# Value projection of a vision tower in tiles of 128 tokens across the groups, with the wait for its stores moved into attention

## The diff under test

A tile of values is now 128 tokens instead of 96, so that there are nine tiles over all 1152 tokens, which may cross the border of two groups. Tiles 0 and 1 are done after the first group's transposes, 2 and 3 after the second's, none after the third's; four of the six accumulations of tiles 4 and 5 are issued on TensorE after the last group's second token layer and ahead of its transposes, the rest after them. Those four use the banks 4, 5, 0 and 1. VectorE empties two of the four before it splits the last group's turned tokens. The turned tokens are split straight into the buffers of all tokens, and GpSimd's copies are gone. The loops over the groups on TensorE and VectorE are unrolled. The wait for the stores is no longer at the end of the first block: SyncE waits for them ahead of its first load of values in attention, and VectorE ahead of its first work on scores.

```diff
+TV = 128
+NTV = N // TV
+V_AFTER = [[0, 1], [2, 3], [], [4, 5, 6, 7, 8]]
+V_BANKS = [4 + i % 2 for i in range(12)] + [(4, 5, 0, 1)[i % 4] for i in range(3 * NTV - 12)]
+V_EARLY = 4
+V_FILL = 2
...
-            bvs = sb("bvs", [T, QKV])
+            bvs = sb("bvs", [TV, QKV])
             hT = sb("hT", [128, KH, G])
-            x2gh = sb("x2gh", [DM, G], F32R)
-            x2gl = sb("x2gl", [DM, G], F32R)
-            x2gs = sb("x2gs", [128, G], F32R)
...
-                sp.dma_start(bvs[:, :], bv.partition_broadcast(T)).then_inc(s_smalld, 16)
+                sp.dma_start(bvs[:, :], bv.partition_broadcast(TV)).then_inc(s_smalld, 16)
...
+                def stores(tiles):
+                    for n in tiles:
+                        sp.wait_ge(s_vsb, 3 * n + 3)
+                        sp.dma_start(v_dram[ds(n * TV, TV), :], vtok[:, n % NT, :]).then_inc(s_vout[n % NT], 16)
...
-                stores(2)
-                stores(3)
-                for t in range(NT):
-                    sp.wait_ge(s_vout[t], 16 * NG)
+                stores(V_AFTER[3])
...
-                    copies(g)
...
-                def turn_and_v(g):
+                def turned(g):
...
-                    for t in range(NT):
-                        for c in range(3):
-                            i = 3 * t + c
-                            wait(pe, s_vsb, g * 9 + (i - 1 if i else 0))
-                            o = B[4 + i % 2][0:T, :]
...
+                def values(i0, i1):
+                    for i in range(i0, i1):
+                        n, c = divmod(i, 3)
+                        g = ((n + 1) * TV - 1) // G
+                        pe.wait_ge(s_x2a, g * 2 + 2)
+                        pe.wait_ge(s_x2d, g * 2 + 2)
+                        if V_BANKS[i] in V_BANKS[0:i]:
+                            pe.wait_ge(s_vsb, i - V_BANKS[0:i][::-1].index(V_BANKS[i]))
+                        cs, ts = slice(c * 512, (c + 1) * 512), slice(n * TV, (n + 1) * TV)
+                        in_parts(pe, B[V_BANKS[i]][:, :], (x2h[:, ts], x2l[:, ts], x2s[:, ts]),
+                                 (wvh[:, cs], wvl[:, cs], wvhh[:, cs], wvrl[:, cs]), True, True).then_inc(s_v, 1)
...
-                turn_and_v(0)
-                with pe.Fori(1, NG - 1) as g:
-                    tok2(g)
-                    tok1(g + 1)
-                    turn_and_v(g)
-                tok2(NG - 1)
-                turn_and_v(NG - 1)
+                turned(0)
+                values(0, 6)
+                tok2(1)
+                tok1(2)
+                turned(1)
+                values(6, 12)
+                tok2(2)
+                tok1(3)
+                turned(2)
+                tok2(3)
+                values(12, 12 + V_EARLY)
+                turned(3)
+                values(12 + V_EARLY, 3 * NTV)
...
-                    wait(act, s_x2T, g * 3)
-                    act.activation(x2gh[:, :], B[2][:, 0:G], ACT.Copy).then_inc(s_x2a, 1)
-                    act.activation(x2gs[DR:128, :], B[3][DR:128, 0:G], ACT.Copy).then_inc(s_x2a, 1)
+                    act.activation(x2h[:, ds(g * G, G)], B[2][:, 0:G], ACT.Copy).then_inc(s_x2a, 1)
+                    act.activation(x2s[DR:128, ds(g * G, G)], B[3][DR:128, 0:G], ACT.Copy).then_inc(s_x2a, 1)
...
+                    gs, tiles = slice(g * G, (g + 1) * G), V_AFTER[g]
+                    first, last = (3 * tiles[0], 3 * tiles[-1] + 3) if tiles else (0, 0)
+                    fill = V_FILL if g == NG - 1 else 0
+                    values(first, first + fill)
                     dve.wait_ge(s_x2a, g * 2 + 1)
...
+                    values(first + fill, last)
                     link.end()
 
-                group(0)
-                with dve.Fori(1, NG) as g:
+                def values(i0, i1):
+                    for i in range(i0, i1):
+                        n, c = divmod(i, 3)
+                        if c == 0:
+                            wait(dve, s_vout[n % NT], n // NT * 16)
+                        cs = slice(c * 512, (c + 1) * 512)
+                        dve.wait_ge(s_v, i + 1)
+                        dve.tensor_tensor(vtok[:, n % NT, cs], B[V_BANKS[i]][:, :], bvs[:, cs],
+                                          ALU.add).then_inc(s_vsb, 1)
+
+                for g in range(NG):
                     group(g)
...
+                for t in range(NT):
+                    sp.wait_ge(s_vout[t], NTV // NT * 16)
                 load_v(0)
...
+                    if g == 0:
+                        for t in range(NT):
+                            dve.wait_ge(s_vout[t], NTV // NT * 16)
                     for b in range(AHEAD):
                         centre(g, b)
```

More of the change, by code:

```diff
@@ L306, in vit_moe_kernel @@
             s_x2d = sem("s_x2d")
-            s_x2T = sem("s_x2T")
             s_v = sem("s_v")
@@ L347, in _ @@
                 sp.dma_start(gr[:, 0:E], gateT[DM:D, :]).then_inc(s_watt, 16)
-                def stores(g):
-                    for t in range(NT):
-                        sp.wait_ge(s_vsb, g * 9 + 3 * t + 3)
-                        sp.dma_start(v_dram[ds(g * G + t * T, T), :], vtok[0:T, t, :]).then_inc(s_vout[t], 16)
-                stores(0)
+                def stores(tiles):
+                    for n in tiles:
+                        sp.wait_ge(s_vsb, 3 * n + 3)
+                        sp.dma_start(v_dram[ds(n * TV, TV), :], vtok[:, n % NT, :]).then_inc(s_vout[n % NT], 16)
+                stores(V_AFTER[0])
                 sp.wait_ge(s_xl, 4)
@@ L358, in _ @@
                 load_raw(sp, 2)
-                stores(1)
+                stores(V_AFTER[1])
                 load_raw(sp, 3)
-                stores(2)
-                stores(3)
-                for t in range(NT):
-                    sp.wait_ge(s_vout[t], 16 * NG)
+                stores(V_AFTER[3])
                 sp.wait_ge(s_watt, 4 * 16)
@@ L375, in _ @@
                                    pattern=[[-1, 128]], channel_multiplier=1).then_inc(s_id, 1)
[L377 to L381, removed]
                 def x_low(g):
@@ L437, in turn_and_v @@
                     ins.then_inc(s_x2ps, 1)
-                    pe.wait_ge(s_x2a, g * 2 + 2)
-                    pe.wait_ge(s_x2d, g * 2 + 2)
-                    for t in range(NT):
-                        for c in range(3):
-                            i = 3 * t + c
-                            wait(pe, s_vsb, g * 9 + (i - 1 if i else 0))
-                            o = B[4 + i % 2][0:T, :]
[L445 to L448, removed]
+                def values(i0, i1):
[9 more added lines that the diff above has]
+                                 (wvh[:, cs], wvl[:, cs], wvhh[:, cs], wvrl[:, cs]), True, True).then_inc(s_v, 1)
                 tok1(0)
@@ L547, in group @@
                                ln, g, s_var, s_std, s_xtok, spare)
-                    if isinstance(g, int):
+                    if g == 0:
                         dve.wait_ge(s_vhi, 1)
@@ L553, in group @@
                                           ALU.subtract).then_inc(s_vlo, 1)
+                    gs, tiles = slice(g * G, (g + 1) * G), V_AFTER[g]
+                    first, last = (3 * tiles[0], 3 * tiles[-1] + 3) if tiles else (0, 0)
+                    fill = V_FILL if g == NG - 1 else 0
+                    values(first, first + fill)
                     dve.wait_ge(s_x2a, g * 2 + 1)
-                    dve.tensor_tensor(x2gl[:, :], B[2][:, 0:G], x2gh[:, :].bitcast(F32),
+                    dve.tensor_tensor(x2l[:, gs], B[2][:, 0:G], x2h[:, gs].bitcast(F32), ALU.subtract).then_inc(s_x2d, 1)
+                    dve.wait_ge(s_x2a, g * 2 + 2)
+                    dve.tensor_tensor(x2s[0:DR, gs], B[3][DR:128, 0:G], x2s[DR:128, gs].bitcast(F32),
                                       ALU.subtract).then_inc(s_x2d, 1)
[L557 to L567, removed]
-                    link.end()
-                group(0)
-                with dve.Fori(1, NG) as g:
+                    values(first + fill, last)
+                    link.end()
+                def values(i0, i1):
[8 more added lines that the diff above has]
+                for g in range(NG):
                     group(g)
```

## What the kernel has to compute

```python
tokens = patchify(x)                                  # 1152 x 768
h = relu(relu(tokens @ W1 + b1) @ W2 + b2)            # 1152 x 192

a = layernorm(h)                                      # 1152 x 192
q, k, v = split(a @ W_qkv + b_qkv, 3)                 # each 1152 x 1536
attn = softmax(q @ k.T) / sqrt(192)                   # 8 heads, 36 x 36 for each image
h = h + (attn @ v) @ W_proj + b_proj

y = layernorm(h)
h = h + experts(y, top_k=2) + shared_expert(y)
```

## The kernel as it stood

| what | value |
|---|---|
| time, median of 3 runs | 659.48 us (650.76 to 669.16) |
| the profiled execution's own time | 653.73 us |
| its span in the profile | 651.9 us |
| TensorE busy in the span | 569.9 us (87%) |
| VectorE, ScalarE, GpSimd busy | 336.4, 243.3, 211.6 us |
| first block | 0 to 155.1 us |
| attention | 155.1 to about 410 us |
| bias-adding evictions of the values | 36, of 687 ns each |
| stores of a tile of values | 12, of 576 KB each, 3.6 us from issue to landing (median) |

### Its profile

How to read it: one execution, slowest core, us unless ns; L and a number is a source line. 1 busy time by engine, 2 the same in 40 slices (tenths; PEclk the granted TensorE clock), 3 DMA queues, 4 the chain that set the end, 5 groups by cost and what they waited for, 6 DMA issues and landing times. The chain is left out here.

```text
span 651.9 us, 12137 instructions
## 1 busy us (share of the span) xinstructions
PE 569.9 (87%) x4512; PEld 517.6 (79%) x4512; DVE 336.4 (52%) x779; ACT 243.3 (37%) x495; POOL 211.6 (32%) x223
## 2 busy tenths in 40 slices
PE   5989898956869988998799789699859999999992
PEld 5988888746859887997699689346559999999991
DVE  3244242351641264065756676489916665666561
ACT  4460503003653567476537553232213223222210
POOL 0222222202084105402340144203355446544332
PEclk9999999978996999999799969759969999999997
DMA  8725131315412200310211000810016898998741
GB/s 295 214 71 160 55 112 39 118 34 148 89 50 55 56 16 3 87 35 0 55 43 25 0 1 0 234 53 14 27 37 141 233 209 204 204 223 211 181 109 10
DMA packets 28957, 62.77 MB, mean 96 GB/s; under 512 B 4500, under 2 KB 18516, under 8 KB 28916
## 3 DMA queue, kind: packets, MB, share of 16 engines
q1 hardware_dynamic: 24312, 58.71, 33.0%
q0 software_dynamic: 4608, 3.55, 4.5%
HBM read 51.62 MB, written 10.62 MB: 95 GB/s over the span
## 5 line engine op out<-in xcount | busy, mean ns | idle before, releaser
L1188 PE MATMUL bank<-xgm,wgm 128*128 128x144 f32 x384 | 82.0, 296 | 0.8 <-ACT xgm L1272 0.5
L1189 PE MATMUL bank<-xgr,wgr 128*128 128x144 f32 x384 | 79.7, 290 | 0.0
L1339 POOL DMA_INDIRECT out<-ys,idx x32 | 48.5, 1516 | 74.6 <-DVE ys L1405 69.7
L746 PE MATMUL bank<-pt,vp 72*128 72x72 f32 x256 | 52.7, 303 | 17.0 <-ACT os L862 17.0
L901 POOL TENSOR_TENSOR pr<-pr,ri 72x288 f32<-72x288 f32 x32 | 21.2, 663 | 136.2 <-DVE ri L968 136.0
L1188 PEld LDWEIGHTS bank<-xgm,wgm 128*128 128x128 f32 x384 | 60.7, 194 | 1.6 <-ACT xgm L1272 0.7
L1189 PEld LDWEIGHTS bank<-xgr,wgr 128*128 128x128 f32 x384 | 61.3, 194 | 0.0
L1277 ACT ACTIVATE sl<-bank 128x288 f32<-128x288 f32 x48 | 19.6, 409 | 109.2 <-PE bank L1189 109.2
L746 PEld LDWEIGHTS bank<-pt,vp 72*128 72x128 f32 x256 | 44.2, 216 | 19.4 <-ACT os L862 14.0
L416 PE MATMUL bank<-xh,w1h 128*128 128x288 f32 x144 | 44.3, 307 | 7.4 <-DVE w1l L533 7.4
L1205 PE MATMUL bank<-wdh,ah 128*72 128x192 f32 x192 | 49.8, 259 | 0.7 <-DVE al L1396 0.7
(11 more groups left out here) (197 smaller groups left out, 1653.1 us busy)
## 6 DMA issues: line engine op xcount, KB each, us to landing
wgm<-in_Wgu SPq DMA_DIRECT2D x16, 768.0 KB, 5.9
wd<-in_Wd SPq DMA_DIRECT2D x16, 576.0 KB, 8.4
v_scratch<-vtok SPq DMA_DIRECT2D x12, 576.0 KB, 3.6
vp<-v_scratch SPq DMA_DIRECT2D x8, 864.0 KB
wgr<-in_Wgu SPq DMA_DIRECT2D x16, 384.0 KB, 7.5
xraw<-in_xT SPq DMA_DIRECT2D x3, 864.0 KB, 7.4
vtok<-in_W SPq DMA_DIRECT2D x6, 384.0 KB, 6.8
x3Tm<-in_Wqp SPq DMA_DIRECT2D x6, 384.0 KB, 3.4
```

The source lines that it names most:

```text
L746: pe.matmul(B[6][:, cs], vp[c][:, at:at + DM], pt[:, b % 2, cs], start=True, stop=True)
L1188: pe.matmul(o, wgm[u][:, f:f + 128], xgm[u][:, :], start=True, stop=False)
L1189: ins = pe.matmul(o, wgr[u][:, f:f + 128], xgr[u][:, :], start=False, stop=True)
L1339: pool.indirect_dma_start(out_rows, bass.IndirectOffsetOnAxis(ap=idx[:, h, e:e + 1], axis=0), ys[e % 2][:, h, :], None, compute_op=ALU.add ...
```

## Timing with the edit

New time over old: 0.9655, so faster.

The changed kernel takes 632.61 us (median of 4 runs, 631.28 to 634.62), the kernel before 662.84 us in the same set of runs (650.76 to 669.16). The ratio is 0.9655, with a 95% interval of 0.961 to 0.970: faster by some 3.5%. The profiled executions have spans of 629.5 and 651.9 us. Two of the four runs of the kernel before (666.20 and 669.16 us) are over 1.5% above its fastest and are left out of the ratio, which so compares 632.6 us with some 655 and not with 662.84.

The account below looks back on a forecast made before the run. TensorE was taken to set the first stage's pace; savings 10.4 + 4.6 + 1.6 + 3.4 + 1 - 0.5 = 20.5 us gave 639 from the median; forecast 638 us, range 627 to 648.

Parts of the forecast that it names:

- The count: First stage, value product: accumulations fall from 36 to 27 at an unchanged 1.155 us each, saving 10.4 us on TensorE's path.
- The wait for the layer norm: Ahead of the last group's transposes: four accumulations kept back fill TensorE's 5.1 us wait, saving about 4.6 us.
- The clock: Last group's stretch, clock 0.88 before: less idling there gives about 1 us back.
- The waits for the split: Each group's wait of about 1.7 us for split turned tokens: third group saves about 1.6 us, last group's wait stays.
- The store wait: End of the first stage: waiting for the last store in attention, behind other work, frees about 3.4 us.
- The load: Wider bias broadcast: adds some tenths of a microsecond of load, taken as 0.5 us lost.
- The sum: Whole kernel: the terms together save 20.5 us, giving 639 us from the median.
- The rival by which a busier TensorE loses its clock later: Later stretches: clock drops 0.05 over 410 us, costing about 23 us or more, 662 to 675; slower by over 2% 0.04.

## Review

### Why the prediction was right in the time and wrong in two of its terms

Cause of the outcome. The change shortened the time from VectorE's first work on the second token layer to the first matmul of attention, called the stretch here, by 23.4 us, and the whole span of the profiled execution by 22.4. Three parts make it up, each found by undoing it alone: fewer accumulations 10.2 us, accumulations kept back as a filling for TensorE's waits 10.35 us, the store wait moved into attention 3.05 us. Behind the stretch the moved store wait gives another 1.5 us or more, through the clock. The forecast was 638 us, within 627 to 648, and 632.6 us were measured.

The count. The prediction said that an accumulation costs the same with 96 or 128 tokens standing in the array, so that nine fewer save 10.4 us. With tiles of 96 tokens put back and everything else left, TensorE's waits stayed as they were and the stretch grew by 10.2 us. VectorE's evictions of the banks still came 1.16 us apart and took 0.69 us in the changed kernel, so VectorE did not become the limit. This step held. The Trainium skill (TensorE: Matmul & The Clock Gate, "Wait — 56ns, not 53.3ns?") has the start-to-start time of matmuls at the full clock go by the columns that stream through, 215.7 ns for 512. Here the starts lie 0.23 us apart with 96 and with 128 tokens, which agrees in kind and is a little more.

The wait for the layer norm. TensorE waited 5.1 us for the normalised tokens ahead of the last group's transposes, and the prediction took 4.6 us of it as filled by four accumulations kept back. The idle time did fall, from 5.1 to 0.4 us. This step held.

The clock. The prediction added about 1 us for a higher clock with less idling in the last group. The mechanism was right, the term too small. With the kept accumulations all moved behind the transposes the stretch grew by 6.9 us: 4.6 of idling, and 2.3 more because after the 5.0 us of idling the granted clock was 0.50 for over 4.6 us, with matmuls of 0.63 us instead of 0.39. With nothing kept back the slower work was 2.65 us. In the kernel before, the last transposes and the first seven matmuls behind them took 1.9 us more than in the changed kernel (an estimate from both timelines: 1.22 against 0.71 us, and 3.06 against 1.70).

The waits for the split. After its transposes each group's tokens are split into high and low parts, and TensorE waited about 1.6 us for that. The prediction gave 1.6 us for the third group's wait and held that the last group's would stay, since VectorE empties two banks ahead of its split there. That step failed. Two of the kept accumulations follow the last transposes, and they need only tokens of the third group, so TensorE ran them while the last tokens were split: the split ended at 118.15 us and TensorE, busy since 116.70, never waited for it. With nothing kept back both waits were there, 3.1 us together. The condition on the accumulations' wait (the group that holds the tile's last token, not the group being turned) was in the diff to be read.

The store wait. The prediction gave 3.4 us, the landing of the last store at the end of the first block. TensorE's idle time ahead of attention fell from 5.0 to 1.6 us, which is that; with the store wait put back alone it was 4.6 us and the stretch 3.05 us longer. The landing vanished behind attention's work: the queries, keys and scores come before the first use of values. What the prediction left out is the clock behind this idling. After 5.0 us of it in the kernel before, and 4.6 us in two executions with the store wait put back, the granted clock over the next 2 to 3 us was 0.50, 0.63 and 0.50, and the queries and keys took 18.7, 18.8 and 19.2 us; in five profiles with 1.6 us of idling it was 1.00, and they took 17.2 to 17.35 us. So the moved wait is worth some 4.6 to 5 us and not 3.4.

The load. The prediction took off 0.5 us for the wider load of the bias. The stretch began 0.38 us earlier and not later, but its start lay anywhere from 30.7 to 32.2 us in the eight profiles, so no run shows this term.

The sum. Undone one by one, the parts of the stretch came to 10.2 + 3.05 + 10.35 = 23.6 us, where the prediction had about 20.5 for the whole; the surplus is the last split, the clock and the load that did not show. Attention then gave 1.5 us back in the profiled execution, although its queries and keys took 1.4 us less: its first group gained 4.5 us and its second lost 6.8, with the granted clock at 0.92 and 0.87 where it had been 0.87 and 1.00. That the total came out near the forecast is in part luck, since attention's length behind the scores wandered by more than the surplus. The rival by which a busier TensorE loses its clock later, for 23 us or more, did not come: the experts took 241.3 us against 241.4, and attention was 1.5 us longer. (The 410 us of work that this rival put at risk stand in no row; attention and the experts lasted 497 us together.)

What stays open is what sets the clock within attention behind the scores. The work there is the same in all eight profiles, and it took from 234.6 to 243.1 us; in two executions of the changed kernel it was 239.6 and 243.0, and 243.1 in both with the store wait put back, which is no more than the changed kernel's own. Medians of sets of runs made at different times also differ by some microseconds (632.6 and 636.2 us for the changed kernel), so the parts are sized by stretches of the profile and not by the medians.

### What to carry to other kernels

Where an accumulation's time goes by its streamed columns, fill the stationary side of the array first: count the accumulations, not the rows. Keep back independent accumulations for the waits that are known to come, and check for each which tokens it truly needs, since those that need none of the new ones fill a second wait for nothing. Price an idle stretch of TensorE with the slow matmuls behind it, read from the granted clock of a narrow window after it. Size the parts of a change in the stretch that holds them and not by the kernel's total, and let that stretch reach past the slow matmuls: here one that ended at the next stage's first matmul missed a third or more of what the store wait costs.

### What the runs showed of the hardware

After idling 5.0 us ahead of the transposes TensorE was granted 0.50 of its clock for over 4.6 us; after 0.4 us there it stayed at 1.00. These are the two levels of 1.2 and 2.4 GHz. After 4.6 to 5.0 us of idling ahead of attention the granted clock over the next 2 to 3 us was 0.50, 0.50 and 0.63 in three profiles; after 1.6 us there it was 1.00 in the five others. A wait of 1.67 us for the split left the clock at 1.00 in the changed kernel's profiles and was followed by 0.50 in one execution of another, with the same work around it, at a cost of 1.55 us. So the same short wait may or may not cost the clock.
